# An embedding-interaction tower on one core: one-hot matrices spread over more quads, the small tables loaded from one array, and the third chunk of fields gathered in the last two groups

## The chip, the cores and the metric

The kernel runs on one core of a Trainium2 chip. The metric is the device time of one execution in microseconds. A profiled execution gives the span from its first to its last instruction; its own time is a little longer than the span.

## What is computed

Each of 2048 rows has 40 ids, one for each of 40 embedding tables of 1000 to 125000 rows of 32 float32. Every pair of fields gives one number, a bilinear form with a 32 x 32 matrix of its own (780 pairs); these and 16 dense values go through three layers.

```python
e = jnp.stack([tbl_0[ids[:, 0]], ..., tbl_39[ids[:, 39]]], axis=1)
vi = embeddings[:, _I_IDX, :]
vj = embeddings[:, _J_IDX, :]
z = jnp.einsum('bke,kef,bkf->bk', vi, W, vj)
h = jnp.concatenate([z, dense_ctx], axis=1)
h = jnp.maximum(h @ W_top1 + b_top1, 0.0)
h = jnp.maximum(h @ W_top2 + b_top2, 0.0)
y = h @ W_top3
```

## The kernel before

**Tiles.** The fields are sorted by the size of their tables and cut into 10 chunks of 4 (`ORDER`, `FPC`); chunk c of a group is one tile `e_t` of 4 x 32 = 128 partitions by 512 batch rows. The batch is cut into 4 groups of 512 rows (`GROUPS`, `B`). A group has 50 quads (`QUADS`): one for each pair of chunks, and five that hold the pairs inside two chunks.

**A quad.** `multiply(n)` makes four tiles `u_ps` on PE (L771, or L765 for the five), as e times W; DVE multiplies them with the partner's `e_t` in two products (L656) into `prod`; `add(n)` on PE (L783) sums over the 32 partitions of each field with a matrix of ones into `z_ps`. After 3 or 8 quads ACT copies `z_ps` to a tile `z_t` (L546). PE takes the quads in pairs: multiply n, side work of n, multiply n+1, the two sums, side work of n+1. Where a quad has fewer than two steps of side work (`sums_first`), a sum stands directly behind each multiply.

**Chunks get their rows in two ways.** *Gather:* POOL issues 16 indirect DMAs for a chunk (4 fields x 4 tiles of 128 rows, L499) into one of 5 slots of `rows`; PE transposes the four tiles into `shared_ps` (L722, the step "turn") and ACT copies that into `e_t` (L511). *One-hot* ("hot", for tables of at most 1250 rows): the table lies in SBUF as 125 partitions by 8 or 10 slices, split into three bfloat16 parts (`last_parts` on DVE, L632 and L635; `first_parts` on ACT). For each slice DVE compares the ids with the row numbers and writes a one-hot matrix `onehot` of 4 fields x 512 (`build`, L626), in one instruction or, where a chunk's tables differ in size, in two; PE multiplies it with the slice's parts (L712, 12 matmuls for a full slice), summing over slices in `shared_ps`; ACT copies the sum to `e_t` (L515). There are 6 slots of `onehot`. The ids come in float16, spread over the partitions, by a DMA of SP for each chunk (`spread_ids`, L426).

**Which chunk goes which way.** `HOT = [3, 3, 3, 3]`: chunks 0, 1 and 2 of every group are one-hot, the other seven are gathered, 28 gathers in all. `GATHER_LIST` sets POOL's order: group by group, chunk by chunk. A gather waits only for its slot, that is for the transpose of the gather five before it.

**What sets the order.** A table, `SIDE`, filled by hand with `place` and `place_pairs`, gives each of the 200 quads its side work: the transposes of gathered chunks, the one-hot matmuls of the next group's chunks 0 to 2, and layers 1 to 3 of the group before ("early" in the last group: its own layer 1 as far as its tiles are there). All side work shares the one bank `shared_ps`, so each result has to be copied off before the next begins. PE, ACT and DVE each go through the table in order. A transpose stands 2 or more quads ahead of the first quad that needs the chunk (`FIRST_QUADS`: 0, 0, 2, 4, 8, 12, 18, 24, 32, 40), except in the later groups, where it stands at quads 0, 5, 9, 15, 21, 27 (29 in the last) and 35 for chunks 3 to 9. `BUILD_QUADS` says behind which quad's products DVE makes a slice: two quads ahead of the quad whose side work uses it, or later where its slot is not free by then. Several slices used at one quad are then made behind one quad.

**The start.** Ahead of quad 0 stand chunks 0 and 1 of group 0 (`BEFORE`); chunk 2 of group 0 is side work of quad 0. The tables of chunk 1 are loaded by four DMAs of SP (L432), those of chunks 0 and 2 by eight DMAs of ACT (L552), 125 KB each but for one of 156 KB. DVE splits chunk 0's tables, makes 6 slices, splits chunk 1's, makes 6, splits chunk 2's, and makes the rest.

Of the kernel before, what the change touches and what calls it, by code (L numbers as in the profile page):

```python
# [19 lines left out]
FPC = P // E  # L20
# [7 lines left out]

HOT = [3, 3, 3, 3]
HOT_CHUNKS = max(HOT)  # L30
# [194 lines left out]
for _g in range(1, GROUPS):  # L225
    place(_g, 0, 1, turn(_g, 3))
    place_pairs(_g, 1, 2, layer1_steps(_g - 1, 0))
# [3 lines left out]
    if _g < LAST:  # L231
# [5 lines left out]
        place(_g, 27, 1, turn(_g, 8))  # L237
        place_pairs(_g, 14, 3, layer1_steps(_g - 1, 3))
        place_pairs(_g, 17, 1, layer2_steps(_g - 1, 0))
        place(_g, 35, 1, turn(_g, 9))  # L240
        place_pairs(_g, 18, 1, layer2_steps(_g - 1, 1))
        place(_g, 37, 1, [("layer3", _g - 1)])
        place_pairs(_g, 19, 6, hot_chunk(_g + 1, 2))
    else:
# [23 lines left out]
for _n, (_g, _c) in enumerate(GATHER_LIST):  # L268
    assert quad_of(("turn", _n)) < _g * N_QUADS + FIRST_QUADS[_c]
HOT_QUADS = [quad_of(step) for step in HOT_STEPS]  # L270

BUILD_QUADS = [max(HOT_QUADS[n] - 2, HOT_QUADS[n - OH_SLOTS] if n >= OH_SLOTS else -1, -1)
               for n in range(len(HOT_STEPS))]

# [27 lines left out]

def dlrm_kernel(nc, tables, ids, ids_hot, ids_first, ids_half, dense_t, w_int, w1, b1, w2, b2, w3, out):
    with ExitStack() as ctx:
# [117 lines left out]
        def _(sp):  # L422
# [6 lines left out]
            def table(c):  # L429
                for f in range(FPC):  # L430
                    at = stage_at + table_at(c, f) * E
                    sp.dma_start(z_flat[:HOT_P, at:at + SLICES[FPC * c + f] * E],  # L432
                                 tables[ORDER[FPC * c + f]].rearrange("(p k) e -> p (k e)", p=HOT_P),
                                 ).then_inc(s_tab[c], 16)

# [69 lines left out]
        def _(act):  # L505
# [30 lines left out]
            def first_parts(c):  # L536
                act.wait_ge(s_tab[c], 16 * FPC)
# [62 lines left out]
        def _(dve):  # L600
# [317 lines left out]
```

## Time and profile before

| what | value |
|---|---|
| time, median of 3 runs | 698.04 us (697.39 to 698.62) |
| the profiled execution's own time | 699.9 us |
| its span | 698.1 us |
| mean granted clock of TensorE | 0.995 |
| PE busy | 651.0 us |
| DVE busy | 550.4 us |
| POOL busy | 433.2 us |
| ACT busy | 72.0 us |
| indirect DMAs issued by POOL | 448 |

Group 0's first product starts at 36.38 us, the other groups' at 189.91, 354.57 and 519.45 us. Busy time is the time in which an engine executes; the idle time before an instruction, and what ended it, stands in square brackets in a timeline. A float32 matmul of the program is two instructions in the trace. An engine's queue of DMA issues has a q behind its name.

### The profile page before, as it was taken

What the parts mean: (1) busy time and instruction counts of PE and PEld (TensorE: products, weight loads), DVE (VectorE), ACT (ScalarE), POOL (GpSimd) and SP (SyncE); (2) the same over time, 40 slices, a digit from 0 to 9 for tenths busy, and PEclk for the clock granted to TensorE, in tenths of its full rate; (3) what the DMA queues carried; (4) which work ended last, traced back from release to release, by engine and by line L of the source; (5) the groups of instructions that cost most, each with busy time, mean ns of one, the idle gap of its engine ahead of it and who ended that gap; (6) DMA issues with size and microseconds to landing.
All of it is one profiled execution on the core that took longest, in us unless ns stands there. A gap on an engine that the chain in (4) does not pass through costs nothing. (4 is left out here: it accounts for less than half of the span.)

```text
span 698.1 us, 12165 instructions
## 1 busy us (share of the span) xinstructions
PE 651.0 (93%) x5310; PEld 203.0 (29%) x5310; DVE 550.4 (79%) x552; ACT 72.0 (10%) x111; POOL 433.2 (62%) x456
## 2 busy tenths in 40 slices
PE   5888887998999999999899999999899999999998
PEld 3322222222233322332223233332223332223223
DVE  2979898999967989778976979877986677777771
ACT  3310000100000100010010101001001011011003
POOL 6777777777777777777777777777777760000000
PEclk9999999999999999999999999999999999999999
DMA  4482200210211202111111120001111100000000
GB/s 139 117 253 67 44 14 13 44 15 14 43 16 15 44 13 41 17 14 14 25 33 17 16 43 13 14 14 14 15 14 16 15 12 1 1 2 1 0 2 0
DMA packets 19209, 21.01 MB, mean 30 GB/s; under 512 B 7946, under 2 KB 17062, under 8 KB 18900
## 3 DMA queue, kind: packets, MB, share of 16 engines
q0 software_dynamic: 14336, 7.37, 8.9%
q1 hardware_dynamic: 3764, 11.79, 5.1%
q10 hardware_dynamic: 1056, 1.07, 0.5%
q8 instruction: 42, 0.69, 0.4%
q14 instruction: 11, 0.09, 0.0%
HBM read 20.14 MB, written 0.06 MB: 29 GB/s over the span
## 5 line engine op out<-in xcount | busy, mean ns | idle before, releaser
L656 DVE TENSOR_TENSOR prod<-u_ps,e_t 128x1024 f32<-128x1024 f32 x400 | 470.9, 1219 | 117.7 <-PE u_ps L771 77.4
L499 POOL DMA_INDIRECT rows<-tbl,ids_sb x448 | 432.3, 965 | 138.3 <-issue 135.9
L771 PE MATMUL u_ps<-e_t,w_sb 32*128 32x512 f32 x1440 | 206.3, 642 | 29.6 <-DVE prod L656 28.4
L783 PE MATMUL z_ps<-prod,ones 128*32 128x512 f32 x1600 | 197.4, 600 | 0.0
L771 PEld LDWEIGHTS u_ps<-e_t,w_sb 32*128 32x128 f32 x1440 | 57.1, 183 | 152.9 <-DVE prod L656 90.5
L690 PE MATMUL shared_ps<-z_t,w_sb 128*128 128x512 f32 x210 | 100.7, 612 | 0.0
L783 PEld LDWEIGHTS z_ps<-prod,ones 128*32 128x32 f32 x1600 | 39.9, 109 | 142.5 <-issue 71.4
L712 PE MATMUL shared_ps<-onehot,tab 125*32 125x512 bf16 x1176 | 76.7, 389 | 3.4 <-DVE onehot L626 2.7
L626 DVE TENSOR_SCALAR onehot<-idh,row_no 125x2048 bf16<-125x2048 f16 (+2 forms) x136 | 75.2, 612 | 0.0
L690 PEld LDWEIGHTS shared_ps<-z_t,w_sb 128*128 128x128 f32 x210 | 36.7, 189 | 61.1 <-issue 48.2
L712 PEld LDWEIGHTS shared_ps<-onehot,tab 125*32 125x32 bf16 x1176 | 29.9, 98 | 59.3 <-issue 24.2
L546 ACT COPY z_t<-z_ps 128x512 f32<-128x512 f32 x28 | 16.4, 585 | 225.3 <-PE z_ps L783 225.3
L511 ACT COPY e_t<-shared_ps 128x512 f32<-128x512 f32 x28 | 16.4, 585 | 88.0 <-PE shared_ps L722 88.0
L765 PE MATMUL u_ps<-e_t,w_sb 32*32 32x512 f32 x640 | 22.8, 600 | 0.0
L743 PE MATMUL shared_ps<-h_sb,w_sb 128*128 128x512 f32 x48 | 22.7, 610 | 0.0
L722 PE MATMUL shared_ps<-eye,rows 128*128 128x128 f32 x112 | 18.8, 292 | 3.2 <-DMA rows<-tbl,ids_sb 3.2
L515 ACT COPY e_t<-shared_ps 128x512 f32<-128x512 f32 x12 | 7.0, 585 | 124.2 <-PE shared_ps L712 124.2
L722 PEld LDWEIGHTS shared_ps<-eye,rows 128*128 128x128 f32 x112 | 12.0, 143 | 26.8 <-issue 21.8
L522 ACT ACTIVATE h_sb<-shared_ps,b_sb 128x512 f32<-128x512 f32 x12 | 8.2, 687 | 88.0 <-PE shared_ps L690 88.0
L632 DVE TENSOR_TENSOR z_t<-z_t 125x1024 f32<-125x1024 f32 (+1 forms) x3 | 3.7, 1235 | 11.6 <-DMA z_t<-tbl 11.6
L743 PEld LDWEIGHTS shared_ps<-h_sb,w_sb 128*128 128x128 f32 x48 | 8.5, 189 | 13.7 <-issue 11.4
L679 PE MATMUL u_ps<-prod,eye_half 8*125 8x512 f16 x8 | 3.9, 641 | 6.4 <-ACT prod L558 6.4
(39 smaller groups left out, 79.8 us busy)
## 6 DMA issues: line engine op xcount, KB each, us to landing
rows<-tbl,ids_sb POOLq DMA_INDIRECT x448, 2.4
idh<-ids_half SPq DMA_DIRECT2D x10, 500.0 KB
w_sb<-w SPq DMA_DIRECT2D x1, 1792.0 KB
w_sb<-w_int SPq DMA_DIRECT2D x1, 1152.0 KB, 10.3
w_sb<-w_int SPq DMA_DIRECT2D x1, 896.0 KB, 9.2
z_t<-tbl ACTq DMA_DIRECT2D x7, 125.0 KB
w_sb<-w_int SPq DMA_DIRECT2D x1, 640.0 KB, 7.9
w_sb<-w SPq DMA_DIRECT2D x1, 512.0 KB
```

The costliest lines, as they stand in the source:

```text
L499: pool.indirect_dma_start(out=rows[:, slot, t * FPC + f, :], out_offset=None, in_=tables[ORDER[FPC * c + f]], in_offset=bass.IndirectOffse ...
L511: act.copy(e_t[:, e_slot(g, c), :], shared_ps[:]).then_inc(s_drained, 1)
L546: act.copy(z_t[:, z_slot(g, TILE_ENDS.index(q)), :], z_ps[:]).then_inc(s_z_out, 1)
L626: dve.tensor_scalar(onehot[:HOT_P, n % OH_SLOTS, f:f + fields, :], idh[:HOT_P, h % IDH_SLOTS, f:f + fields, :], row_no[:HOT_P, at:at + 1], ...
L656: dve.tensor_tensor(prod[:, n % PROD_SLOTS, 2 * half:2 * half + 2, :], u_ps[:, bank:bank + 2, :], e_i, ALU.mult).then_inc(s_prod, 1)
L690: return pe.matmul(ps, w1_sb[:, t, m * P:(m + 1) * P], z_t[:, z_slot(g, t), :], start=start, stop=stop)
L712: mm = pe.matmul(shared_ps[E * f:E * f + E, :], tab[:HOT_P, part, at:at + E], onehot[:HOT_P, n % OH_SLOTS, f, :], start=(kk == 0 and part ...
L722: mm = pe.transpose(shared_ps[:, t * P:(t + 1) * P], whole_rows[:, slot, t, :], eye[:])
L743: mm = pe.matmul(shared_ps[:], w2_sb[:, k, m * P:(m + 1) * P], h1_sb[:, k, :], start=(k == 0), stop=(k == N_M1 - 1))
L765: mm = pe.matmul(u_ps[E * s:E * s + E, half_banks(n, unit), :], w_sb[E * r:E * r + E, q * P + E * s:q * P + E * s + E], e_t[E * r:E * r + ...
L771: mm = pe.matmul(u_ps[:, half_banks(n, r), :], w_sb[E * r:E * r + E, q * P:(q + 1) * P], e_t[E * r:E * r + E, e_slot(g, QUADS[q][0]), :], ...
L783: mm = pe.matmul(z_ps[E * unit:E * unit + E, :], ones[:, E - FPC - FPC * pos:2 * E - FPC - FPC * pos], prod[:, n % PROD_SLOTS, unit, :], s ...
```

## The change

`HOT` becomes `[3, 3, 2, 2]`: chunk 2 of groups 2 and 3 is gathered. There are 30 gathers then (480 indirect DMAs), 84 one-hot slices in place of 104, and 10 chunks that are one-hot in place of 12. The two new gathers stand first among those of their group. Their transposes stand at quad 0 of the group, and that of chunk 3 moves to quad 1. In groups 1 and 2, where the one-hot matmuls of the next group's chunk 2 no longer stand in quads 88 to 98 (138 to 148), the last part of layer 1 is spread over four pairs, layer 2 over four, and layer 3 has a pair.

`BUILD_QUADS` is made from the last slice backwards: a slice is made at least one quad ahead of the next one, as far as its slot is free by then.

The tables of chunks 0 to 2 come as one array, `hot_tables`, which the host lays out by concatenation: one DMA a chunk. ACT issues chunk 0's, SP chunk 1's, and chunk 2's behind the first piece of W. DVE splits chunk 2's tables behind all 16 slices of chunks 0 and 1.

```diff
-HOT = [3, 3, 3, 3]
+HOT = [3, 3, 2, 2]
...
 for _g in range(1, GROUPS):
-    place(_g, 0, 1, turn(_g, 3))
+    if HOT[_g] < 3:
+        place(_g, 0, 1, turn(_g, 2))
+    place(_g, 0 if HOT[_g] == 3 else 1, 1, turn(_g, 3))
...
+        else:
+            place_pairs(_g, 14, 4, layer1_steps(_g - 1, 3))
+            place(_g, 35, 1, turn(_g, 9))
+            place_pairs(_g, 18, 2, layer2_steps(_g - 1, 0))
+            place_pairs(_g, 20, 2, layer2_steps(_g - 1, 1))
+            place_pairs(_g, 22, 1, [("layer3", _g - 1)])
...
-BUILD_QUADS = [max(HOT_QUADS[n] - 2, HOT_QUADS[n - OH_SLOTS] if n >= OH_SLOTS else -1, -1)
-               for n in range(len(HOT_STEPS))]
+
+BUILD_QUADS = [0] * len(HOT_STEPS)
+for _n in reversed(range(len(HOT_STEPS))):
+    _ahead = HOT_QUADS[_n] - 2
+    if _n + 1 < len(HOT_STEPS):
+        _ahead = min(_ahead, BUILD_QUADS[_n + 1] - 1)
+    BUILD_QUADS[_n] = max(_ahead, HOT_QUADS[_n - OH_SLOTS] if _n >= OH_SLOTS else -1, -1)
...
             def table(c):
-                for f in range(FPC):
-                    at = stage_at + table_at(c, f) * E
-                    sp.dma_start(z_flat[:HOT_P, at:at + SLICES[FPC * c + f] * E],
-                                 tables[ORDER[FPC * c + f]].rearrange("(p k) e -> p (k e)", p=HOT_P),
-                                 ).then_inc(s_tab[c], 16)
+                sp.dma_start(words(stage_at, c), hot_tables[:, table_at(c, 0) * E:table_at(c + 1, 0) * E]).then_inc(
+                    s_tab[c], 16)
...
             w_piece(0)
+            for c in range(2, HOT_CHUNKS):
+                table(c)
...
-            for c in range(HOT_CHUNKS):
-                for f in range(FPC if c != 1 else 0):
-                    at = stage_at + table_at(c, f) * E
-                    act.dma_start(z_flat[:HOT_P, at:at + SLICES[FPC * c + f] * E],
-                                  tables[ORDER[FPC * c + f]].rearrange("(p k) e -> p (k e)", p=HOT_P),
-                                  ).then_inc(s_tab[c], 16)
+            act.dma_start(words(stage_at, 0), hot_tables[:, 0:table_at(1, 0) * E]).then_inc(s_tab[0], 16)
...
-            early = [n for n in range(len(HOT_STEPS)) if BUILD_QUADS[n] == -1]
-            for c in range(HOT_CHUNKS):
-                last_parts(c)
-                for n in early[c * OH_SLOTS:(c + 1) * OH_SLOTS]:
+
+            for n in range(len(HOT_STEPS)):
+                if n == 0:
+                    last_parts(0)
+                if n == OH_SLOTS:
+                    last_parts(1)
+                if n == slice_no(2, 0):
+                    for c in range(2, HOT_CHUNKS):
+                        last_parts(c)
+                if BUILD_QUADS[n] == -1:
                     build(n)
```

The order on DVE, in group 1, where chunk 0 of group 2 is made and used (quads 46 of group 0 on). Before; `prod` are products, two a quad, `onehot` slices:

```order
L656 TENSOR_TENSOR prod<-u_ps,e_t 128x1024 x24
L626 TENSOR_SCALAR onehot<-idh,row_no 125x2048 x3
L656 TENSOR_TENSOR prod<-u_ps,e_t 128x1024 x4
L626 TENSOR_SCALAR onehot<-idh,row_no 125x2048 x3
L656 TENSOR_TENSOR prod<-u_ps,e_t 128x1024 x4
L626 TENSOR_SCALAR onehot<-idh,row_no 125x2048 x2
L656 TENSOR_TENSOR prod<-u_ps,e_t 128x1024 x16
```

After, the same place, up to the slice behind quad 60:

```order
L668 TENSOR_TENSOR prod<-u_ps,e_t 128x1024 x18
L634 TENSOR_SCALAR onehot<-idh,row_no 125x2048
L668 TENSOR_TENSOR prod<-u_ps,e_t 128x1024 x2
L634 TENSOR_SCALAR onehot<-idh,row_no 125x2048
L668 TENSOR_TENSOR prod<-u_ps,e_t 128x1024 x2
L634 TENSOR_SCALAR onehot<-idh,row_no 125x2048
L668 TENSOR_TENSOR prod<-u_ps,e_t 128x1024 x2
L634 TENSOR_SCALAR onehot<-idh,row_no 125x2048
L668 TENSOR_TENSOR prod<-u_ps,e_t 128x1024 x2
L634 TENSOR_SCALAR onehot<-idh,row_no 125x2048
L668 TENSOR_TENSOR prod<-u_ps,e_t 128x1024 x2
L634 TENSOR_SCALAR onehot<-idh,row_no 125x2048
```

Bunches of three, three and two slices behind quads 58, 60 and 62 have become one slice behind each quad from 55 on.

The order on PE where group 2 ends and group 3 begins. Before; the one-hot matmuls (L712) are chunk 2's for group 3, L722 is the transpose of its chunk 3:

```order
L771 MATMUL u_ps<-e_t,w_sb 128x512 x4
L783 MATMUL z_ps<-prod,ones 32x512 x4
L712 MATMUL shared_ps<-onehot,tab 32x512 x3
L765 MATMUL u_ps<-e_t,w_sb 32x512 x16
L783 MATMUL z_ps<-prod,ones 32x512 x4
L771 MATMUL u_ps<-e_t,w_sb 128x512 x4
L783 MATMUL z_ps<-prod,ones 32x512 x4
L722 MATMUL shared_ps<-eye,rows 128x128 x4
L765 MATMUL u_ps<-e_t,w_sb 32x512 x16
L783 MATMUL z_ps<-prod,ones 32x512 x4
L771 MATMUL u_ps<-e_t,w_sb 128x512 x4
L690 MATMUL shared_ps<-z_t,w_sb 128x512 x4
```

After; L734 is now the line of the transposes, and the first of them is chunk 2's:

```order
L783 MATMUL u_ps<-e_t,w_sb 128x512 x4
L795 MATMUL z_ps<-prod,ones 32x512 x4
L777 MATMUL u_ps<-e_t,w_sb 32x512 x16
L795 MATMUL z_ps<-prod,ones 32x512 x4
L783 MATMUL u_ps<-e_t,w_sb 128x512 x4
L795 MATMUL z_ps<-prod,ones 32x512 x4
L734 MATMUL shared_ps<-eye,rows 128x128 x4
L777 MATMUL u_ps<-e_t,w_sb 32x512 x16
L795 MATMUL z_ps<-prod,ones 32x512 x4
L734 MATMUL shared_ps<-eye,rows 128x128 x4
L783 MATMUL u_ps<-e_t,w_sb 128x512 x4
L702 MATMUL shared_ps<-z_t,w_sb 128x512 x4
```

The last one-hot matmuls are gone from the end of group 2, and a second transpose has come to the start of group 3. POOL's row is "DMA rows<-tbl,ids_sb 128x32 x448" before and x480 after, without anything between.

The order on ACT at the start. Before; `z_t` is where the tables are staged, `prod` holds the first ids, `idh` their spread form:

```order
L548 DMA prod<-ids_first 8x512
L552 DMA z_t<-tbl 125x256 x7
L552 DMA z_t<-tbl 125x320
L556 ACT_TABLE_LOAD
L556 COPY warm<-ones 128x1
L558 CAST prod<-prod 8x512
```

After:

```order
L561 DMA prod<-ids_first 8x512
L562 DMA z_t<-hot_tables 125x1024
L564 ACT_TABLE_LOAD
L564 COPY warm<-ones 128x1
L566 CAST prod<-prod 8x512
L569 CAST idh<-u_ps 125x2048
```

Seven of eight issues of table loads are gone from ahead of ACT's first work.

## Rows read from the trace of the kernel before

**Rows 1.** busy time of each engine, share of the span, instructions (the page)

```profile
PE 651.0 (93%) x5310; PEld 203.0 (29%) x5310; DVE 550.4 (79%) x552; ACT 72.0 (10%) x111; POOL 433.2 (62%) x456
```

**Rows 2.** windows of groups 0, 1 and 3: length, busy us (instructions), clock

```profile
core 0: us, PE busy (x) PEld busy (x) DVE busy (x) ACT busy (x) POOL busy (x), PEclk, DMA share, GB/s
36.38:189.91 153.53, 134.22 (x1308) 37.40 (x1300) 136.93 (x142) 9.95 (x17) 116.66 (x122) 0.98 0.23 55
189.91:354.57 164.66, 158.39 (x1322) 49.02 (x1318) 135.11 (x135) 14.50 (x24) 124.99 (x131) 1.00 0.14 24
519.45:678.84 159.39, 158.21 (x1058) 48.35 (x1051) 117.81 (x100) 14.59 (x24) 40.08 (x43) 1.00 0.04 6
```

**Rows 3.** timeline of PE in group 3: start us, us, what [idle before]

```profile
557.38 1.14 PE L771 MATMUL u_ps<-e_t,w_sb 32*128 32x512 f32 x8
...
561.37 1.98 PE L690 MATMUL shared_ps<-z_t,w_sb 128*128 128x512 f32 x4
...
563.29 1.14 PE L771 MATMUL u_ps<-e_t,w_sb 32*128 32x512 f32 x8
```

**Rows 4.** timeline of DVE in group 0, no side work

```profile
96.26 10.03 DVE L656 TENSOR_TENSOR prod<-u_ps,e_t 128x1024 f32<-128x1024 f32 x8
```

**Rows 5.** timeline of DVE, then PE, in group 1: slices for group 2

```profile
225.07 2.36 DVE L656 TENSOR_TENSOR prod<-u_ps,e_t 128x1024 f32<-128x1024 f32 x2 [0.69 <-PE u_ps L771]
227.35 2.07 DVE L626 TENSOR_SCALAR onehot<-idh,row_no 125x2048 bf16<-125x2048 f16 x3
...
231.95 2.36 DVE L656 TENSOR_TENSOR prod<-u_ps,e_t 128x1024 f32<-128x1024 f32 x2 [0.27 <-issue]
...
230.70 1.14 PE L771 MATMUL u_ps<-e_t,w_sb 32*128 32x512 f32 x8 [0.71 <-DVE prod L656]
```

**Rows 6.** groups by line and shape: count, busy us, mean ns, idle before

```profile
L712 PE MATMUL shared_ps<-onehot,tab 125*32 125x512 bf16 x1176 | 76.7, 389 | 3.4 <-DVE onehot L626 2.7 <-ACT e_t L515 0.7
...
L626 DVE TENSOR_SCALAR onehot<-idh,row_no 125x2048 bf16<-125x2048 f16 x64 | 45.0, 760 | 0.0
```

**Rows 7.** POOL's issues: groups from 16:41 and 512:572, then the timeline

```profile
L499 POOL DMA_INDIRECT rows<-tbl,ids_sb x18 | 19.9, 1104 | 5.5 <-issue 5.5
...
L499 POOL DMA_INDIRECT rows<-tbl,ids_sb x49 | 46.2, 944 | 14.9 <-issue 14.9
...
3.78 1.10 POOL L499 DMA_INDIRECT rows<-tbl,ids_sb  x1 [2.13 <-DMA ids_sb<-ids]
...
106.52 0.94 POOL L499 DMA_INDIRECT rows<-tbl,ids_sb  x1 [0.30 <-issue]
...
571.39 0.94 POOL L499 DMA_INDIRECT rows<-tbl,ids_sb  x1 [0.30 <-issue]
```

**Rows 8.** timeline of PE at three transposes of gathered rows

```profile
108.89 1.11 PE L722 MATMUL shared_ps<-eye,rows 128*128 128x128 f32 x4 [2.83 <-DMA rows<-tbl,ids_sb]
109.94 2.09 PE L771 MATMUL u_ps<-e_t,w_sb 32*128 32x512 f32 x8
...
552.95 0.66 PE L722 MATMUL shared_ps<-eye,rows 128*128 128x128 f32 x4
...
591.31 0.66 PE L722 MATMUL shared_ps<-eye,rows 128*128 128x128 f32 x4
```

**Rows 9.** window of PE: length, busy us (instructions), granted clock

```profile
108.50:112.00 3.50, 3.10 (x16) 0.51 0.06 9
```

**Rows 10.** timeline of the start: ACT's queue, DVE, PE

```profile
1.36 7.28 ACTq L552 DMA_DIRECT2D z_t<-tbl  x8
...
13.45 1.23 DVE L632 TENSOR_TENSOR z_t<-z_t 125x1024 f32<-125x1024 f32 x1 [11.58 <-DMA z_t<-tbl]
...
33.24 1.14 PE L771 MATMUL u_ps<-e_t,w_sb 32*128 32x512 f32 x8 [0.78 <-ACT e_t L515]
```

**Rows 11.** timeline of DVE: first products of quads 78 and 100

```profile
282.86 1.23 DVE L656 TENSOR_TENSOR prod<-u_ps,e_t 128x1024 f32<-128x1024 f32 x1 [1.16 <-PE u_ps L771]
...
354.57 2.36 DVE L656 TENSOR_TENSOR prod<-u_ps,e_t 128x1024 f32<-128x1024 f32 x2 [0.38 <-PE u_ps L771]
```

More of the change, by code:

```diff
@@ L237 @@
         place(_g, 27, 1, turn(_g, 8))
[L238 to L243, printed above, removed]
+        if HOT[_g + 1] == 3:
+            place_pairs(_g, 14, 3, layer1_steps(_g - 1, 3))
+            place_pairs(_g, 17, 1, layer2_steps(_g - 1, 0))
+            place(_g, 35, 1, turn(_g, 9))
+            place_pairs(_g, 18, 1, layer2_steps(_g - 1, 1))
+            place(_g, 37, 1, [("layer3", _g - 1)])
+            place_pairs(_g, 19, 6, hot_chunk(_g + 1, 2))
+        else:
+            place_pairs(_g, 14, 4, layer1_steps(_g - 1, 3))
+            place(_g, 35, 1, turn(_g, 9))
+            place_pairs(_g, 18, 2, layer2_steps(_g - 1, 0))
+            place_pairs(_g, 20, 2, layer2_steps(_g - 1, 1))
+            place_pairs(_g, 22, 1, [("layer3", _g - 1)])
     else:
@@ L300, in use_of, with dlrm_kernel @@
     return use("hot", HOT_LIST.index((g, c))) if c < HOT[g] else use("turn", GATHER_LIST.index((g, c)))
-def dlrm_kernel(nc, tables, ids, ids_hot, ids_first, ids_half, dense_t, w_int, w1, b1, w2, b2, w3, out):
+def dlrm_kernel(nc, tables, hot_tables, ids, ids_hot, ids_first, ids_half, dense_t, w_int, w1, b1, w2, b2, w3, out):
     with ExitStack() as ctx:
@@ L536, in first_parts @@
             def first_parts(c):
-                act.wait_ge(s_tab[c], 16 * FPC)
+                act.wait_ge(s_tab[c], 16)
                 act.copy(parts(c, 0), upper_halves(stage_at, c)).then_inc(s_parts, 1)
@@ L630, in last_parts @@
             def last_parts(c):
-                dve.wait_ge(s_tab[c], 16 * FPC)
+                dve.wait_ge(s_tab[c], 16)
                 dve.tensor_tensor(words(left_at, c), words(stage_at, c), upper_halves(stage_at, c),
@@ L636, in last_parts @@
                                   ALU.subtract).then_inc(s_lo, 1)
-            early = [n for n in range(len(HOT_STEPS)) if BUILD_QUADS[n] == -1]
-            for c in range(HOT_CHUNKS):
-                last_parts(c)
-                for n in early[c * OH_SLOTS:(c + 1) * OH_SLOTS]:
+            for n in range(len(HOT_STEPS)):
[7 more added lines that the diff above has]
+                if BUILD_QUADS[n] == -1:
                     build(n)
-            for n in early[HOT_CHUNKS * OH_SLOTS:]:
-                build(n)
             for n in range(ALL_QUADS):
@@ L895 @@
             IDS_ROWS, IDS_COLS),
+        "hot_tables": np.concatenate([x[f"tbl_{f}"].reshape(HOT_P, -1) for f in ORDER[:FPC * HOT_CHUNKS]], axis=1),
         "ids_first": x["ids"][:B, ORDER[:FIRST_IDS]].T,
@@ L904 @@
     }
-    for f in range(FIELDS):
+    for f in ORDER[FPC * min(HOT):]:
         arrays[f"tbl_{f}"] = x[f"tbl_{f}"]
@@ L913 @@
     y = nc.dram_tensor("y", (GROUPS, B), F32, kind="ExternalOutput").ap()
-    dlrm_kernel(nc, [ap[f"tbl_{f}"] for f in range(FIELDS)], ap["ids"], ap["ids_hot"], ap["ids_first"], ids_half, ap["dense_t"], ap["w_int"],
+    tables = {f: ap[f"tbl_{f}"] for f in ORDER[FPC * min(HOT):]}
+    dlrm_kernel(nc, tables, ap["hot_tables"], ap["ids"], ap["ids_hot"], ap["ids_first"], ids_half, ap["dense_t"], ap["w_int"],
                 ap["w1"], ap["b1"], ap["w2"], ap["b2"], ap["w3"], y)
```

## The prediction

> **What bounds the kernel now.** I read the page's busy times first: PE is busy for 93% of the span, DVE for 79%, POOL for 62% [rows 1]. That invites "TensorE is the bound, POOL has room", and both halves need a closer look. The windows by group of 512 rows come next [rows 2]. In group 3 PE is busy for 158.2 of 159.4 us: bound throughout. In group 1 it is 158.4 of 164.7 us, and group 2 is alike: some 6 us of holes each. In group 0 PE idles for 19 of 153.5 us, and DVE is busy for 137 of them.
>
> Where are the holes? A pair of quads (two multiplies, two sums, side work between) takes two shapes. A pair that only PE limits, with two layer-1 steps as side work, takes 563.29 - 557.38 = 5.91 us, of which the steps are 1.92 [rows 3], so the pair itself is 4.0 (4.4 where each sum goes right behind a multiply). A DVE left to itself makes eight products in 10.03 us, 2.5 us a quad, 5.0 a pair [rows 4]. So a pair without side work is DVE's, one with two steps is PE's. Where one-hot slices are built, DVE makes three in one gap between products: 225.07 to 231.95 is 6.88 us for a pair [rows 5], while PE's need is 4.0 plus 36 matmuls at 0.065 us [rows 6], 6.3; PE waits 0.71 us there [rows 5]. Two pairs further DVE has nothing to build and waits for PE.
>
> POOL is the third reader. Between gathers it waits for nothing but its own issue: 49 indirect DMAs in 46.2 + 14.9 us, 1.247 us each, so 20.0 us for the 16 of a gather [rows 7]. It runs from 3.8 us to 572.33 without a stop [rows 7] for 28 gathers. That it is "62% busy" hides that it never rests. In group 0 PE stands at its door: the fifth gather's last issue ends at 107.46 [rows 7], PE has waited 2.83 us when it starts to transpose that gather at 108.89 [rows 8], and then ran at the lower clock, 0.51 granted over the next 3.5 us [rows 9]. Landing therefore takes 108.89 - 107.46 = 1.43 us. Later the distance grows, to some 59 us at 591.31 [rows 8], the transpose of the 26th gather, which is chunk 7 of group 3 (its last issue ended two gathers, 40 us, before 572.33).
>
> **Part by part.** *Start.* DVE waits 11.58 us for the tables while ACT issues eight transfers for 7.28 us [rows 10]. With one transfer per chunk, and the last split of chunk 2's tables (two operations of some 1.25 us) moved behind all of chunk 1's slices, the first multiply, now at 33.24 us [rows 10], comes earlier by something between 0 (if the same bytes land no sooner) and 7.5 (5 us of issuing and 2.5 of splitting); I take 5. Of that nothing is left at 108.89: the gathers 3 and 5 can't be there sooner, POOL's start hangs on the small index load alone, and PE's wait there grows instead. Chunk 2's tables now go ahead of W's second piece on SP's queue; that piece is wanted at quad 2, and I cost this at nothing, since a wait for it would end inside PE's wait for gather 5.
>
> *Slices made evenly.* The count in group 0 stays. There DVE is the bound, and moving slices removes no work from it; the four slices of chunk 1 made during PE's wait for gather 5, and gaps closed between bunches, are worth 0 to 5 us, I take 3. In groups 1 and 2 the nine pairs from quad 60 to 77 go from DVE's 6.9 or 6.7 to what PE needs (about 6.1 with three slices, since one slice in each quad makes a DVE pair of 2 x (2.28 + 0.69) = 5.9, by 227.35 - 225.07 for two products and 2.07 / 3 for a slice [rows 5]): about 2.3 us a group.
>
> *Chunk 2 gathered.* In quads 78 to 99 of group 1 the work now takes 354.57 - 282.86 = 71.7 us [rows 11]. What remains of it is 8 pairs of two steps at 5.9, one pair with layer 3 at 6.1 and two empty pairs at DVE's 5.0: 63.3. That is 8.4 us a group, of which 102 x 0.065 = 6.6 are the one-hot matmuls and the rest waits. Group 2 saves the same. Chunk 2's transposes cost 0.66 us each [rows 8]; of that 0.3 is left in the pair at the start of groups 2 and 3, where DVE's 5.0 covers the rest. If DVE's cover is gone, it is 0.66.
>
> So PE and DVE alone would bring chunk 7 of group 3 to its transpose earlier by 3 + 2.3 + 8.4 + 2.3 + 8.4 - 0.6 = 24 us, at 567.5.
>
> *What POOL makes of it.* The two new gathers stand in the queue ahead of all of group 2's and group 3's: 32 more issues on an engine that never stops. Chunk 7 of group 3 is now the 28th gather, not the 26th, and the 28th ends on POOL where it ends today, at 572.33, plus 1.43 for landing: 573.8. One correction: where DVE builds slices, POOL is slower. It needs (19.9 + 5.5) / 18 = 1.41 us an issue in the stretch from 16 to 41 us, against 1.247 late in the run [rows 7]. Over the 448 issues that is 572.33 - 3.8 - 448 x 1.247 = 9.9 us for 104 slices; 20 slices are no longer made, which is worth 0 to 2 us. I take 1, since these were the short ones spread over groups 1 and 2. So PE can start that transpose at 572.8, not at 567.5: the gain is 591.31 - 572.8 = 18.5 us. PE takes its work in order, so a transpose that waits for its rows holds every multiply and sum behind it, and with them DVE's products. Waits of 1 to 3 us appear ahead of it, at chunks 7 and 8 of group 2 (the 20th and 21st gather) and at chunks 5, 6 and 7 of group 3. Chunk 7 decides: from chunk 5 to 7 PE takes 591.31 - 552.95 = 38.4 us [rows 8] and POOL 40.0, and behind chunk 7 the transposes stand farther apart (quads 171, 179, 185), so that POOL gets ahead again. From there on nothing changes, and PE is the bound: 698.1 - 591.31 = 106.8 us to the end, as now. Span 698.1 - 18.5 = 679.6. The profiled execution took 699.9, 1.8 more than its span and 1.9 more than the median of the runs, 698.04. The median then is 698.04 - 18.5 = **679.5 us**.
>
> This makes the forecast little dependent on the shakiest terms. Start and group 0 together could give 0 or 5, and each group 8 or 11; as long as PE gains over 18.5 us, POOL sets the time.
>
> **The rivals.** *PE decides after all.* POOL sheds more of its 9.9 us, for instance because the start becomes less crowded. For it: POOL's longest issues are in the first 41 us. Against: as many slices are still built there. At POOL's clean rate the 28th gather would end at 3.8 + 448 x 1.247 = 562.5 and land at 564, and PE's 24 us would count: 674. The same rival in the other direction, PE gaining only 15, gives 683.
>
> *POOL gets slower.* Spread slices meet POOL one by one, and each may hold it longer than slices in a row, where POOL loses once for several. Doubling the mean loss of 0.1 us a slice for the 84 that are left adds 8 us: 688. Half of it, or one more fall to the lower clock after the last wait (the transpose and the multiply from 108.89 on took 1.11 + 2.09 us for 0.66 + 1.14 elsewhere [rows 3, 8], 1.4 us more), gives 681 to 684.
>
> *POOL is held for the whole of each slice: slower than before.* At a mean of 0.75 us a slice [rows 6], 84 slices hold POOL for some 60 us in place of 8: the 28th gather would end near 624, and the end be 624 + 1.4 + 106.8 = 732 span. From 18.5 us of added delay on POOL the kernel is no longer faster. The trace speaks against it: 26 slices fell into the 25 us from 16 to 41, and POOL lost only 18 x 0.16 = 3 us there [rows 7]. The Trainium skill, page "SBUF — State Buffer", section "Who interferes with whom", says that a VectorE operation in a two-port mode and GpSimd shut each other out for a whole instruction. Read as one full blocking for each slice that rule gives the 732; the 3 us for 26 slices show that it mostly misses POOL's moment of need.
>
> *The change doesn't act.* If PE's holes were not DVE's slices but something else that stays, only the one-hot matmuls go, 13 us, and the time is 685; no change at all would need these matmuls to be hidden, which rows of a PE that is busy for 158.4 of 164.7 us exclude.
>
> **How the numbers follow.** POOL sets it, 677 to 682: 0.64. PE sets it, 673 to 676: 0.13. POOL slower, a clock fall, or a smaller PE gain, 683 to 690: 0.17. Within 0.2%: 0.03. Slower by the held POOL: 0.03. About 0.2% is what a measurement of this kernel can tell from no change. The range 674 to 686 takes in the first three cases but their ends. Faster 0.94, same 0.03, slower 0.03.
>
> **What would show it.** Right: the changed kernel's 28th gather ends on POOL near 571, PE transposes chunk 7 of group 3 at 572 to 574 after a short wait on the gathered rows, and such waits stand at chunks 7 and 8 of group 2 too; the matmuls wait for a product of DVE less in groups 1 and 2; quads 78 to 99 of group 1 take 63 us; the first multiply comes near 28 us without any gain left at the transpose of gather 5. Wrong: no wait on gathered rows behind group 0 (then PE's sum decides), or POOL's issues over 1.28 us in the mean (then the third rival).

## The result, and the profile after

The changed kernel takes 688.29 us (687.36 to 688.66, 4 runs) where the kernel before takes 698.33 beside it (697.39 to 699.67, 4 runs): a ratio of 0.9856 [0.9841, 0.9871], 10.0 us faster. The direction was right; 679.5 was 8.8 us too low, and the result lies above the range.

The page of the kernel after: busy time of each engine, then the shares of the chain that ended last.

```profile
PE 643.9 (94%) x5114; PEld 198.0 (29%) x5114; DVE 535.8 (78%) x516; ACT 72.1 (11%) x111; POOL 469.3 (68%) x488
...
POOL 64%; issue 20%; PE 15%; DMA 1%; ACT 0%; DVE 0%
```

PE has 7 us less to do than in [rows 1], DVE 15 less, and the chain runs along POOL and its own issuing up to a point, then along PE. Where that point is shows PE's timeline after: the transposes that wait for gathered rows, in square brackets for how long. They are the transposes of gathers 5, 20, 21 and 28.

```profile
111.22 1.11 PE L734 MATMUL shared_ps<-eye,rows 128*128 128x128 f32 x4 [4.67 <-DMA rows<-tbl,ids_sb]
...
418.51 0.66 PE L734 MATMUL shared_ps<-eye,rows 128*128 128x128 f32 x4 [1.98 <-DMA rows<-tbl,ids_sb]
...
439.69 0.66 PE L734 MATMUL shared_ps<-eye,rows 128*128 128x128 f32 x4 [1.36 <-DMA rows<-tbl,ids_sb]
...
579.68 0.66 PE L734 MATMUL shared_ps<-eye,rows 128*128 128x128 f32 x4 [0.71 <-DMA rows<-tbl,ids_sb]
```

These are places that the prediction named. Gathers 26 and 27 (chunks 5 and 6 of group 3), named too, are waited for 0.82 and 0.76 us, and gather 19, which was not named, 0.27. The last one decides: 579.68 where 572.8 was predicted. From there to the end of the span (686.5) it is 106.8 us, as predicted. POOL's last issue for that transpose:

```profile
577.27 0.94 POOL L512 DMA_INDIRECT rows<-tbl,ids_sb  x1 [0.30 <-issue]
```

It ends at 578.2; predicted was 571.4, and before the same 448th issue ended at 572.3 [rows 7]. So POOL has become slower over as many issues of the same kind.

The windows of the four groups after, to be read against [rows 2] (length, then busy us of each engine, the granted clock, the DMA share):

```profile
36.16:190.93 154.77, 134.09 (x1284) 36.88 (x1284) 136.15 (x141) 9.96 (x17) 118.51 (x120) 0.97 0.22 53
190.93:345.35 154.42, 152.06 (x1220) 45.65 (x1216) 128.15 (x117) 13.93 (x23) 117.55 (x122) 1.00 0.13 21
345.35:505.32 159.97, 154.49 (x1224) 46.28 (x1220) 128.20 (x117) 14.60 (x24) 121.88 (x126) 0.99 0.10 14
505.32:664.70 159.38, 156.50 (x1048) 47.90 (x1044) 115.40 (x98) 15.19 (x25) 85.45 (x91) 1.00 0.07 11
```

Group 1 became 10.2 us shorter, as its terms said (2.3 + 8.4). Group 2 should have done the same and became only 4.9 us shorter: there PE stands at POOL's door, waits 3.6 us in all for gathers 19 to 21, and behind the wait for gather 20 runs for 3.3 us at a granted clock of 0.50, the lower of its two levels (1.2 GHz):

```profile
419.40:422.70 3.30, 3.30 (x28) 0.50 0.15 20
```

Group 0 took 1.2 us more instead of 3 less. Group 3 is as long as it was.

### The profile page after: what moved, and what is told of

Read it like the earlier page. It is cut to its first block, busy times and chain, and to the rows that moved or that the text cites. A ratio compares the mean times of both kernels' runs of the same rounds, so it can differ in the third digit from the quotient of the medians.

```text
span 686.5 us, 11754 instructions
## 1 busy us (share of the span) xinstructions
PE 643.9 (94%) x5114; PEld 198.0 (29%) x5114; DVE 535.8 (78%) x516; ACT 72.1 (11%) x111; POOL 469.3 (68%) x488
## 4 chain that ended last, share of the span: by engine, by line
POOL 64%; issue 20%; PE 15%; DMA 1%; ACT 0%; DVE 0%
POOL rows L512 64%; PE u_ps L783 4%; PE z_ps L795 4%; PE shared_ps L702 3%; PE shared_ps L755 1%; PE u_ps L837 1%; PE u_ps L702 1%; PE shared_ps L707 1%; DMA ids_sb<-ids 0%; DMA rows<-tbl,ids_sb 0%; PE u_ps L777 0%; PE shared_ps L734 0%; DVE prod L668 0%; ACT h_sb L601 0%; ACT y_sb L605 0%
## 5 line engine op out<-in xcount | busy, mean ns | idle before, releaser
L512 POOL DMA_INDIRECT rows<-tbl,ids_sb x480 | 468.5, 976 | 148.1 <-issue 145.9
L724 PE MATMUL shared_ps<-onehot,tab 125*32 125x512 bf16 x972 | 64.0, 397 | 7.8 <-DVE onehot L634 7.1
L634 DVE TENSOR_SCALAR onehot<-idh,row_no 125x2048 bf16<-125x2048 f16 (+2 forms) x100 | 63.4, 664 | 0.0
L724 PEld LDWEIGHTS shared_ps<-onehot,tab 125*32 125x32 bf16 x972 | 25.2, 99 | 52.9 <-issue 24.1
L734 PE MATMUL shared_ps<-eye,rows 128*128 128x128 f32 x120 | 20.1, 291 | 10.6 <-DMA rows<-tbl,ids_sb 10.6
L734 PEld LDWEIGHTS shared_ps<-eye,rows 128*128 128x128 f32 x120 | 12.9, 143 | 36.3 <-issue 18.4
L535 ACT ACTIVATE h_sb<-shared_ps,b_sb 128x512 f32<-128x512 f32 x12 | 8.2, 687 | 98.3 <-PE shared_ps L702 98.3
L540 ACT ACTIVATE h_sb<-shared_ps,b_sb 128x512 f32<-128x512 f32 x6 | 4.1, 687 | 49.6 <-PE shared_ps L755 49.6
```

Of the source, the lines that this page charges most:

```text
L512: pool.indirect_dma_start(out=rows[:, slot, t * FPC + f, :], out_offset=None, in_=tables[ORDER[FPC * c + f]], in_offset=bass.IndirectOffse ...
L634: dve.tensor_scalar(onehot[:HOT_P, n % OH_SLOTS, f:f + fields, :], idh[:HOT_P, h % IDH_SLOTS, f:f + fields, :], row_no[:HOT_P, at:at + 1], ...
L724: mm = pe.matmul(shared_ps[E * f:E * f + E, :], tab[:HOT_P, part, at:at + E], onehot[:HOT_P, n % OH_SLOTS, f, :], start=(kk == 0 and part ...
L734: mm = pe.transpose(shared_ps[:, t * P:(t + 1) * P], whole_rows[:, slot, t, :], eye[:])
```

## What the experiments were to tell apart

Two theories on why POOL fell back. **Slices one by one**: a slice that stands alone between products costs POOL more than one in a bunch. **More work for POOL**: the 32 new issues, or what PE and the DMAs do differently, slow it, and the order of the slices has nothing to do with it. The kernels of one set ran on one chip (the first four runs below, the next four, the last two). Diffs are against the changed kernel. In all of them POOL's 448th issue, the last of the 28th gather, is the number to look at.

### The change without the even slices

```diff
-BUILD_QUADS = [0] * len(HOT_STEPS)
-for _n in reversed(range(len(HOT_STEPS))):
...
+BUILD_QUADS = [max(HOT_QUADS[n] - 2, HOT_QUADS[n - OH_SLOTS] if n >= OH_SLOTS else -1, -1)
+               for n in range(len(HOT_STEPS))]
```

> The changed kernel with one part undone: slices are made in bunches again, two quads ahead, as in the kernel before; the third chunk is gathered in groups 2 and 3 and the tables come as one array. Slice theory (single slices hold POOL up, 15.8 us over its clean rate up to the 28th gather for 84 slices, 0.19 each, against 0.095 in bunches): the 28th gather ends on POOL at 571 to 573 and not at 578.2, and the time is 681 to 684. Rival A (POOL is slowed by what comes with the two gathers or with the one array, not by how slices are spread): the 28th gather ends at 577 to 579 and the time stays at 687 to 689. Rival B (the even slices gave much of PE's gain and POOL's delay is beside the point): slower than the changed kernel, 690 to 693.

681.68 us (680.86 to 683.12), a ratio of 0.9772 [0.9756, 0.9788]. The timelines of POOL (the 448th issue) and of PE (the transpose that needs it) in this kernel:

```profile
569.82 0.95 POOL L508 DMA_INDIRECT rows<-tbl,ids_sb  x1 [0.30 <-issue]
...
572.29 0.66 PE L730 MATMUL shared_ps<-eye,rows 128*128 128x128 f32 x4
```

POOL is back at 570.8, with all 480 issues and a third chunk gathered twice, so the new issues don't slow it; the order of the slices does. The rivals' 577 to 579 for POOL and 690 to 693 for the time are not met. The even slices cost the change 6 to 7 us: 688.29 against 681.68, or, beside the kernel before on the same chip each time, a gain of 10.0 in place of 16.1. PE now comes to the transpose just as the rows are there (0.09 us of waiting), so in this execution PE and POOL tie.

### Even slices alone, and the tables alone

The first keeps `HOT` at `[3, 3, 3, 3]`, the second takes back the even slices too, so that only the start is left of the change.

```diff
-HOT = [3, 3, 2, 2]
+HOT = [3, 3, 3, 3]
```

> The changed kernel with another part undone: chunk 2 is one-hot in all four groups, as before, the slices spread one to a quad, the tables in one array. Slice theory: 104 single slices at 0.19 us put POOL some 10 us behind the kernel before, but with 28 gathers that costs nothing behind group 0; groups 1 and 2 gain 2 to 3 us each at their bunches, group 0 loses 1: 693 to 696. Rival A, that spreading alone gave most of the gain: under 692. Rival B, that POOL's delay costs here too: 698 or more.

> Only the third part of the change: the tables in one array with one transfer a chunk, and chunk 2's split behind chunk 1's slices; one-hot chunks and bunches as before. Theory: nothing, since the first product came at 36.2 us with it and 36.4 without, and PE waits for the fifth gather behind it anyway: 697 to 699. Rival, that the start is worth what the prediction said and is lost to something else in the changed kernel: first product at 31 to 33 us, 694 to 696.

Even slices alone: 694.54 us, 0.9947 [0.9931, 0.9964]. The start alone: 698.14 us, 1.0005 [0.9994, 1.0016]: worth nothing. With seven gathers a group PE comes to the gathers of group 1 from 5 to 21 us behind POOL in both kernels, to those of groups 2 and 3 from 25 to 66, so POOL's loss is not felt behind group 0, and the even slices show what they give PE and DVE: groups 1 and 2 take 161.3 and 162.0 us in place of the 164.4 and 165.1 of the start alone, 3.1 us each (2.3 predicted), while group 0 takes 154.9 in place of 152.3. Chunk 2 gathered, without even slices, takes 164.4 to 156.6 and 165.1 to 156.7: 8 us a group, as predicted. Against the 697.78 us of the kernel before on that chip the parts alone are worth 16.1 us and 3.2, and together they are worth 10.0: the even slices shorten PE's way to POOL's door and move the door back.

### Is it the comparison, or only that DVE is busy?

The comparison that writes a slice behind quad 6 or later is replaced by a fill of the same bytes with zero at the same place; what the one-hot chunks of groups 1 to 3 compute is left out.

```diff
+                    if BUILD_QUADS[n] >= 6:
+                        dve.memset(onehot[:HOT_P, n % OH_SLOTS, f:f + fields, :], 0.0).then_inc(s_hot, 1)
+                        continue
                     dve.tensor_scalar(onehot[:HOT_P, n % OH_SLOTS, f:f + fields, :],
```

> The changed kernel, in which the slices behind the start (those of groups 1 to 3) are filled with zeros by DVE in place of the comparison: same place, same waits, same number, so only the kind of operation differs; the one-hot chunks of groups 1 to 3 are left out of the computation by that. Slice theory in the form that the comparison, and not DVE's being busy, holds POOL up: POOL runs at its clean 1.247 us an issue behind the start, the 28th gather ends at 564 to 567, the time is then set by PE, 677 to 681 (less if a fill is much shorter than 0.7 us). Rival, that any DVE work at that place, or the number of gathers, slows POOL: the 28th gather still ends at 575 or later, 685 to 689.

684.05 us, 0.9801 [0.9785, 0.9818]. POOL's issues grouped, from 43 us to the end of the 28th gather (count, busy us, mean ns, idle time before): the changed kernel, the kernel before, the one without even slices, and this one.

```profile
L512 POOL DMA_INDIRECT rows<-tbl,ids_sb x419 | 408.6, 975 | 127.7 <-issue 127.7
```

```profile
L499 POOL DMA_INDIRECT rows<-tbl,ids_sb x420 | 402.2, 958 | 128.0 <-issue 127.7 <-PE shared_ps L722 0.3
```

```profile
L508 POOL DMA_INDIRECT rows<-tbl,ids_sb x418 | 400.3, 958 | 127.5 <-issue 127.2 <-PE shared_ps L698 0.3
```

```profile
L512 POOL DMA_INDIRECT rows<-tbl,ids_sb x418 | 395.4, 946 | 127.5 <-issue 126.9 <-PE shared_ps L758 0.3 <-PE shared_ps L737 0.3
```

With fills an issue takes 946 ns, as in stretches without slices (944 [rows 7]), with comparisons in bunches 958, with single ones 975. DVE's being busy with fills costs POOL nothing; the comparison does. The 28th gather ended at 565.7, inside the expected 564 to 567, but the time missed the expected 677 to 681. One group of DVE's shows a reason: a fill takes 912 ns where a comparison takes some 750, and an idle 0.16 us stands ahead of it.

```profile
L635 DVE MEMSET onehot<- 125x1024 uint32 x48 | 43.8, 912 | 7.8 <-issue 7.5 <-PE u_ps L786 0.3
```

So DVE, the bound of group 0, was busy there for 139.3 us in place of 136.2, group 0 took 154.6 us, and PE came to the transpose of the 28th gather at 574.60 without a wait, 8.9 us behind POOL's last issue for it: here PE sets the time.

### How a slice holds an issue

DVE, then POOL, in the changed kernel, quads 20 and 21 of group 0:

```profile
102.43 0.74 DVE L634 TENSOR_SCALAR onehot<-idh,row_no 125x2048 bf16<-125x2048 f16 x1
103.09 2.34 DVE L668 TENSOR_TENSOR prod<-u_ps,e_t 128x1024 f32<-128x1024 f32 x2
105.36 0.74 DVE L634 TENSOR_SCALAR onehot<-idh,row_no 125x2048 bf16<-125x2048 f16 x1
...
102.62 1.37 POOL L512 DMA_INDIRECT rows<-tbl,ids_sb  x1 [0.30 <-issue]
104.29 0.94 POOL L512 DMA_INDIRECT rows<-tbl,ids_sb  x1 [0.30 <-issue]
105.54 1.37 POOL L512 DMA_INDIRECT rows<-tbl,ids_sb  x1 [0.30 <-issue]
107.22 0.94 POOL L512 DMA_INDIRECT rows<-tbl,ids_sb  x1 [0.30 <-issue]
```

The slice ends at 103.17, the issue at 103.99, 0.82 later; the next slice at 106.10, its issue at 106.91, 0.81 later. A bunch of three in the kernel before, first DVE, then POOL:

```profile
220.05 2.08 DVE L626 TENSOR_SCALAR onehot<-idh,row_no 125x2048 bf16<-125x2048 f16 x3
...
220.34 1.27 POOL L499 DMA_INDIRECT rows<-tbl,ids_sb  x1 [0.31 <-issue]
221.91 1.02 POOL L499 DMA_INDIRECT rows<-tbl,ids_sb  x1 [0.30 <-issue]
```

Its first slice ends at 220.79, its third at 222.12; the issues end at 221.61 and 222.94, both again 0.82 later. Of the 42 issues of the changed kernel that took over 0.965 us between 43 us and the end of the 28th gather, 33 end 0.80 to 0.84 us behind the end of a slice and 9 end 0.12 behind one: each is held until the slice that it met is over, and then goes on.

The kernel before has nearly as many such issues, 40, up to the end of its run, and the kernel without even slices, which makes the same slices as the changed one, has 33. The main difference is what one costs over a free issue's 0.945: 12.7 us over 42, 0.30 each, against 5.9 over 40 and 5.0 over 33, 0.15 each. In a bunch an issue slips in between two slices, having waited for a rest of one.

Single slices can fall into step with POOL. Counted from a slice's end, the held issue ends at 0.82, a free one follows, and the next begins at 0.82 + 0.30 + 0.94 + 0.31 = 2.37. DVE's period is 105.36 - 102.43 = 2.93 us, so its next slice runs from 2.19 to 2.93: the issue begins inside it and is held to its end, at the same point as the last. As long as a slice stands in every period, every pair of issues then takes a DVE period, and POOL loses the period less two free issues, 2.93 - 2 x 1.249 = 0.43. This does not hold all the time. In the changed kernel 24 of the 42 held issues are in step (an issue and the next but one both end 0.8 us behind a slice), in six stretches, and they cost 8.3 of the 12.7 us; without even slices none is. The other 18 are chance meetings.

DVE is held too. First DVE, then POOL, in the changed kernel:

```profile
99.41 0.85 DVE L634 TENSOR_SCALAR onehot<-idh,row_no 125x2048 bf16<-125x2048 f16 x1
...
98.79 0.95 POOL L512 DMA_INDIRECT rows<-tbl,ids_sb  x1 [0.30 <-issue]
```

Seven of the 48 slices of four fields behind 43 us took 0.85 to 0.96 us for 0.74. All seven began 0.50 to 0.61 us into an issue and ended 0.51 or 0.52 behind its end; that issue itself was not held. A slice that begins 0.02 us into an issue, as at 218.32, costs neither anything. So, by these rows, the two exclude each other only in parts of an issue, and there whichever comes first is served first.

The Trainium skill, page "SBUF — State Buffer", section "Who interferes with whom", says that VectorE in a two-port mode and GpSimd take a shared pair of ports in turn, who comes first for a whole instruction, and that an operation with at most one SBUF input outside these modes doesn't contend. The traces agree where the slice comes first (the held issues end at a fixed distance behind its end) and for fills, which hold none. Where POOL comes first they don't show a whole instruction: a slice that begins inside an issue is at most 0.22 us longer. They don't show the port itself, nor which mode the comparison ran in.

That step-lock makes a forecast of its own: a slower DVE costs POOL more. A fill of 0.27 us behind every slice from quad 6 on stretches the period and touches nothing that POOL or PE needs.

```diff
...
+                        if n >= 6:
+                            dve.wait_ge(s_pad, pads)
+                            dve.memset(ids_hot_sb[:], 0).then_inc(s_pad, 1)
+                            pads += 1
```

> The changed kernel with a fill of 80x256 int32 (0.27 us, of a kind that left POOL alone in the run with fills) behind each group of slices that DVE makes behind quad 6 and later, so that the period of a DVE quad with a slice grows from 2.93 to some 3.2 us. Lock theory: a slice that holds POOL up sets POOL's phase for the next slice, POOL then makes two issues in each such period, and loses the period less 2 x 1.249: the issues that are hit grow from 1.37 to 1.6 us, 2 issues to every slice, and the 28th gather ends at 582 to 587. Rival, slices hit POOL at whatever phase they meet it: the issues that are hit stay at 1.0 to 1.4 us, mixed, and the 28th gather ends at 575 to 580.

693.12 us in the one execution that there is. DVE, then POOL, in this kernel:

```profile
260.15 0.74 DVE L635 TENSOR_SCALAR onehot<-idh,row_no 125x2048 bf16<-125x2048 f16 x1
260.89 0.27 DVE L677 MEMSET ids_hot_sb<- 80x256 int32 x1
261.09 2.29 DVE L670 TENSOR_TENSOR prod<-u_ps,e_t 128x1024 f32<-128x1024 f32 x2
263.29 0.74 DVE L635 TENSOR_SCALAR onehot<-idh,row_no 125x2048 bf16<-125x2048 f16 x1
...
260.12 1.59 POOL L513 DMA_INDIRECT rows<-tbl,ids_sb  x1 [0.30 <-issue]
262.02 0.94 POOL L513 DMA_INDIRECT rows<-tbl,ids_sb  x1 [0.30 <-issue]
263.26 1.59 POOL L513 DMA_INDIRECT rows<-tbl,ids_sb  x1 [0.30 <-issue]
```

The period is 3.14 us and POOL loses 3.14 - 2.50 = 0.64 in each; from 260 to 276 us six held issues follow each other at 1.59, where the changed kernel has none above 1.42. That is the lock's own mark, and chance meetings alone don't give it. The 28th gather ends at 583.1, inside the expected 582 to 587 and not at the rival's 575 to 580, but this is in part luck: 20 issues are in step and cost 9.8 us (24 and 8.3 in the changed kernel), not two issues to every slice as expected, and 31 others cost 7.5 us (18 and 4.4). Most of what this kernel loses in addition comes from meetings out of step.

### Even slices in one half of the run

In the first kernel only the slices made in group 0 (those for group 1) are even; in the second only those made later. The diff is the first kernel's; in the second `a` and `b` change places behind the `=`.

```diff
+BUNCHED = [max(HOT_QUADS[n] - 2, HOT_QUADS[n - OH_SLOTS] if n >= OH_SLOTS else -1, -1)
+         for n in range(len(HOT_STEPS))]
+BUILD_QUADS = [b if b < N_QUADS else a for a, b in zip(BUNCHED, BUILD_QUADS)]
```

> The changed kernel with the slices for group 1 (made in group 0) one to a quad, those for groups 2 and 3 in bunches as before. In the changed kernel the gathers 3 to 7 took 105.2 us on POOL, in the bunched one 101.2; the slice theory puts that 4 us onto the bunched kernel's 570.8 for the 28th gather: 574 to 575.5, and since PE already waits there, the time is the bunched kernel's plus 4: 684 to 687. Rival, that only the slices in groups 1 and 2 matter: 571 and 681 to 683.

> The mirror of the run before: slices for group 1 in bunches, those for groups 2 and 3 one to a quad. Slice theory: 3 to 4 us more on POOL than the bunched kernel, in gathers 11 to 13 and 18 to 21: the 28th gather ends at 573.5 to 575; PE alone would gain 4 us by the even slices and then waits for POOL: 684 to 686. Rival, that even slices in groups 1 and 2 are the good part and only group 0's do harm: 571 to 572 and 677 to 679.5.

Even first: 685.72 us, 0.98 [0.9769, 0.9831], the 28th gather at 574.4. Even later: 685.47 us, 0.9802 [0.9772, 0.9832], the 28th gather at 575.6, 0.6 later than expected. Both times are as expected, the first by another way. PE's timelines, the transpose of gather 5 in the first kernel and of gather 28 in the second:

```profile
112.09 1.12 PE L738 MATMUL shared_ps<-eye,rows 128*128 128x128 f32 x4 [4.74 <-DMA rows<-tbl,ids_sb]
```

```profile
577.08 0.66 PE L738 MATMUL shared_ps<-eye,rows 128*128 128x128 f32 x4 [0.74 <-DMA rows<-tbl,ids_sb]
```

In the second kernel POOL's loss reaches the end as a wait at the 28th gather, like in the changed kernel. In the first it is paid at once: PE waits 4.74 us for gather 5, group 0 takes 156.5 us, and at the 28th gather PE is 2.0 us behind the rows, so POOL no longer sets the time there. In these two kernels a delay of POOL in group 0 is paid at gather 5, a later one at gather 28.

### Bunches placed for POOL and DVE both

If bunches are cheap for POOL, and single slices good for PE in groups 1 and 2, bunches set early in each group might have both. Group 0's slices in fours, those of groups 1 and 2 in threes, six slots being what there is:

```diff
+AT = {(1, 0): [10] * 4 + [12] * 4, (1, 1): [22] * 4 + [25] * 4, (1, 2): [38] * 4 + [42] * 4 + [45] * 2}
+for _g in (1, 2):
+    AT[_g + 1, 0] = [N_QUADS * _g + _q for _q in [2] * 3 + [6] * 3 + [11] * 2]
+    AT[_g + 1, 1] = [N_QUADS * _g + _q for _q in [16] * 3 + [20] * 3 + [24] * 2]
+for _n, (_, _h, _kk) in enumerate(HOT_STEPS):
+    if HOT_LIST[_h] in AT:
+        BUILD_QUADS[_n] = AT[HOT_LIST[_h]][_kk]
...
```

> The changed kernel with the slices in bunches again, but placed by hand where DVE waits for PE: behind quads 2 and 6 (three each), 11 (two), 16, 20 (three each), 24 (two) of groups 1 and 2, and in fewer, larger bunches of four in group 0. Theory: POOL loses once for each bunch (some 0.25 us, 6 us for 24 bunches behind the start in the bunched kernel), here 19 bunches, so the 28th gather ends at 569 to 571; PE's holes at DVE's bunches close, 3 to 4 us, but PE has to wait for POOL: 679.5 to 681.5. Rival, that a bunch costs POOL by its slices and not once: 572 or later, 682 and more.

685.90 us, 0.9804: 4.4 above the expected range. The 28th gather ended at 571.4, just over the expected 569 to 571, and groups 1 and 2 took 154.7 and 155.0 us, 1.8 less than without even slices. But group 0 took 160.2. There, DVE's bunch of four slices (eight instructions) and PE:

```profile
156.21 3.38 DVE L643 TENSOR_SCALAR onehot<-idh,row_no 125x1536 bf16<-125x1536 f16 x8
...
160.87 2.09 PE L792 MATMUL u_ps<-e_t,w_sb 32*128 32x512 f32 x8 [3.29 <-DVE prod L677]
```

No product is made for 3.4 us, PE waits 3.29, and eight multiplies then take 2.09 us for 1.14: the granted clock is 0.50 in the 6.7 us behind it (the lower level, 1.2 GHz). So in the next kernel the places of groups 1 and 2 were kept, with the old rule for group 0 (the diff is against the kernel just shown), and the change without even slices ran beside it once more:

```diff
-BUILD_QUADS = [0] * len(HOT_STEPS)
...
+BUILD_QUADS = [max(HOT_QUADS[n] - 2, HOT_QUADS[n - OH_SLOTS] if n >= OH_SLOTS else -1, -1)
+               for n in range(len(HOT_STEPS))]
-AT = {(1, 0): [10] * 4 + [12] * 4, (1, 1): [22] * 4 + [25] * 4, (1, 2): [38] * 4 + [42] * 4 + [45] * 2}
+AT = {}
...
```

> The bunched kernel, with the slices for groups 2 and 3 at the places of the run with bunches placed by hand (three behind quads 2, 6, 16, 20, two behind 11 and 24), and those for group 1 as before the change. In the run placed by hand groups 1 and 2 took 1.8 us less each on PE than in the bunched one, and POOL's gathers 11 to 14 and 18 to 21 some 0.7 us less each four; what it lost, 9.4 us, it lost in group 0's bunches of four. So PE should come to the transpose of the 28th gather near 569 and POOL end that gather at 569 to 570.5: 679.5 to 681.5, up to 1.5 us below the bunched kernel. Rival, that the places make no difference to POOL: 28th gather at 571, the same as the bunched kernel.

> The bunched kernel once more, beside the mixed one on the same chip: 681 to 683, the 28th gather's end on POOL at 570 to 573.

On one chip, beside 699.51 us for the kernel before: the mixed order 680.47 us (679.44 to 680.97), 0.9727 [0.9704, 0.9751]; the change without even slices 682.26, 0.9761 [0.9737, 0.9786]. The forecast was up to 1.5 us less; it is 1.8. The five runs of the one (679.44 to 680.97) and of the other (681.53 to 683.41) don't overlap, but the intervals of the two ratios do, so that the difference is likely and not certain. Either is faster than both kernels of the case. In the second the 28th gather ended at 570.6, as expected, and PE came 1.3 us behind its rows without a wait, so there PE set the time. PE's timeline at the 28th gather in the mixed order:

```profile
571.89 0.66 PE L737 MATMUL shared_ps<-eye,rows 128*128 128x128 f32 x4 [0.73 <-DMA rows<-tbl,ids_sb]
```

There POOL sets the time again. The gather ended at 570.4, inside the expected 569 to 570.5, but only 0.2 us earlier than in the kernel without even slices beside it; PE came at 571.2, not near the expected 569.

## Why the prediction was right in its mechanism and wrong in its number

**Right.** POOL never rests, and its 28th gather sets the time; the waits stand at the gathers named; behind the transpose at 579.68 nothing changed (106.8 us). Quads 78 to 99 of group 1 took 63.9 us (281.50 to 345.35) for the 63.3 worked out. Chunk 2 gathered was worth 8 us a group, the even slices 2.4 us in quads 60 to 77 of group 1 (57.8 to 55.4) for 2.3. That the start leaves no gain behind gather 5 was right too. The 567.5 at which PE and DVE alone were to come to the deciding transpose no run shows; the nearest, with fills and without a wait at any gather, came at 574.60.

**The step that failed** is the correction in "What POOL makes of it": POOL loses 9.9 us to slices, "20 slices are no longer made, which is worth 0 to 2 us. I take 1". The mean over bunches, 9.9 / 104 = 0.095 us, was kept for slices that stand alone. Measured is (578.22 - 3.78 - 448 x 1.247) / 84 = 15.8 / 84 = 0.188. In place of a loss of 8.9 us that is 6.9 more, all of the difference between 572.8 and 579.68. The growth lies behind 43 us, where single slices begin: POOL loses 13.4 us from there on in the changed kernel and 6.2 in the kernel before, ahead of it 2.4 and 3.7.

The doubled mean was a rival of the prediction, with 688 us; its reason, that POOL loses once for several slices in a row, is what the traces show, but the doubling was a round figure, so that it hits the measured time is luck. As a part of 0.17 it was given too small a chance, and its 688 lay outside the stated range. The sign set for being wrong, over 1.28 us an issue, was just met ((578.22 - 3.78 + 0.30) / 448 = 1.283), but it pointed to the 732 us of the third rival and could not tell the second from it.

A hint stood in the prediction's own numbers: with a slice in every quad DVE's period is 2.9 us, by its 2.28 + 0.69, and POOL's two issues 2.49; where two periods lie that near and one engine holds the other, a mean over other patterns need not hold. The row of 26 slices that cost 3 us [rows 7] was one of bunches, and what speaks for bunches was read as speaking for slices.

The rival of the held POOL (732 us) failed for a reason that can now be told: an issue is indeed held until the slice's end, but only from a point inside it at which the two exclude each other, so a meeting costs a rest of a slice, in the mean 0.15 us in bunches and 0.30 in single slices, not 0.75, and many slices meet no issue at that point.

**The conversion to a median** is the other 1.9 us (6.9 + 1.9 = 8.8). The profiled execution of before was 1.9 us above its median, and I took the gain off the median. But the end is tied to POOL's start and its 448 issues, which don't fall with the median of a kernel that PE bounded: 572.8 + 106.8 + 1.8 = 681.4 would have been the consistent number. The change without even slices, where POOL ended at 570.8 for the 571.4 of the sum, took 681.7 and 682.3.

**Group 0** was forecast 3 us shorter and took 1.2 more. The even slices slow gather 5 by POOL (its transpose starts at 111.22, before at 108.89 [rows 8]), and gaps of DVE's that they close end inside that longer wait. The clock was 0.50 over 6.7 us behind it:

```profile
108.80:115.50 6.70, 4.28 (x20) 0.50 0.09 12
```

That is twice as long as in [rows 9]. How often the clock falls in group 0 differs between executions of one order: without even slices there, the group took 151.1 us at a mean granted clock of 1.00 in one kernel and up to 154.4 at 0.97 in another (six profiled kernels, 152.9 in the mean), with even slices 154.8, 154.9 and 156.5, all at 0.97. So even slices lose some 2.5 us there in place of winning 3, and how much of it is the clock's stays open.

**The start.** The forecast of the first multiply 5 us earlier, at 28, was wrong; it came at 31.79, and the first product at 36.16 for 36.38. ACT's queue and DVE after:

```profile
1.36 0.27 ACTq L562 DMA_DIRECT2D z_t<-hot_tables  x1
...
13.23 1.23 DVE L640 TENSOR_TENSOR z_t<-z_t 125x1024 f32<-125x1024 f32 x1 [11.37 <-DMA z_t<-hot_tables]
...
31.27 4.97 DVE L634 TENSOR_SCALAR onehot<-idh,row_no 125x1536 bf16<-125x1536 f16 x12
```

The issuing shrank from 7.28 us [rows 10] to 0.27, and DVE starts 0.2 us earlier: the issuing was not what it waited for. That the bytes were late is likely and not shown. Of the bounds, 0 and 7.5, the lower one was nearly met; I took 5. It cost nothing, since gather 5 waits anyway.

## What to carry to other kernels

Where an engine off the bound works without a stop, count its work up to each place at which another waits for it, and ask of every change how it moves that count: here POOL, 68% busy, sets the time. A loss by contention, averaged over one pattern, does not hold for another: if two engines meet periodically, work out both periods and where each meeting ends, since they may fall into step. Here work that disturbs a neighbour was better placed in short bunches, where the bound engine could spare them; bunches of four slices in group 0 starved PE for 3.3 us and cost its clock.

## What the runs showed of the hardware that was not expected

- An indirect-DMA issue on POOL that meets a one-hot comparison on DVE ends at a fixed 0.82 us (or 0.12) behind the end of that comparison. In the stretches in which both are in step DVE sets POOL's pace by this: two issues per DVE period, 2.93 us in the changed kernel and 3.14 with a longer period, where POOL alone needs 2.50.
- The comparison is held as well: begun 0.50 to 0.61 us into such an issue, it took 0.85 to 0.96 us for 0.74.
- A fill of the same bytes by DVE leaves POOL at 946 ns an issue, though it takes longer than the comparison (912 ns for some 750).
- One transfer of a chunk's tables, issued in 0.27 us, brought them hardly sooner than four of 125 KB each, part of eight issued over 7.28 us: DVE started at 13.23 for 13.45.
